# Gate and up of a feed-forward layer: pairs of token tiles as seven products of 256 columns, activations turned a pair later

### What does this kernel compute?

```python
def linear_dsv3(x, wq, w_scale):           # act_quant, then dequantise: 128-column blocks of x by their amax
    xq, xs = act_quant(x)
    xdq = (xq.reshape(T, K // BS, BS) * xs[:, :, None]).reshape(T, K)
    wdq = (wq.reshape(N // BS, BS, K // BS, BS) * w_scale[:, None, :, None]).reshape(N, K)
    return xdq @ wdq.T

g = linear_dsv3(xf, w1, w1_scale)          # [1024, 512] x [512, 1792]
u = linear_dsv3(xf, w3, w3_scale)
h = jax.nn.silu(g) * u
y = linear_dsv3(h, w2, w2_scale)           # [1024, 1792] x [1792, 512]

x = x + _layernorm(attention(_layernorm(x)))      # 1024 tokens, 32 heads, 8 key/value heads
x = x + _layernorm(feed_forward(_layernorm(x)))
```

### Which lines change?

In chunks 2 to 6, two token tiles are taken together. With the tiles' rows and the weights' inner dimension and columns (gate, up) each cut in two, the 2 x 2 block product becomes seven products, each 128 tokens by 256 columns over an inner length of 256, in banks of their own (two accumulate on another's bank). VectorE makes the four sums of token blocks once, in chunk 1, from an unsplit copy that ScalarE leaves for six of the tiles, and five sums of products for each pair. GpSimd makes four sums of weights a chunk; the scaling of weights goes from GpSimd to ScalarE. Turned activations are used a pair later, tokens are ordered by fours, so that a hidden block is stored in four parts and loaded by one DMA. The loops are written out.

```diff
+        FIRST_W, COPIED = 2, NT - 2
+        W_BANKS = {"P1": psT[:, 0, :], "P2": psT[:, 0, :], "P6": psT[:, 1, :], "P7": psS[:, 0, 0:BANK], "P5": psS[:, 0, BANK:S],
+                   "P4": psS[:, 1, 0:BANK], "P3": psS[:, 0, BANK:S]}
+        W_ORDER = ("P1", "P6", "P7", "P5", "P4", "P2", "P3")
+        W_SUMS = ("both", "three", "up_early", "gate_early", "up_late")
+        T_ORDER, HI_ORDER = ("T1", "T3", "T2", "T4"), ("B11", "B21", "B22", "T3", "T1", "T2", "T4", "D0", "D1")
+        HALF_ORDER = ("S3", "S1", "S2", "S4")
...
+        def raw_block(name):
+            return raw_up[:, 0 if name[1] == "1" else 2:2 if name[1] == "1" else KT, 0 if name[2] == "1" else CW:CW if name[2] == "1" else 2 * CW]
+
+        def t_sum_of(name):
+            return raw_block("B12") if name == "T3" else t_sums[name][:]
+
+        def weight_block(slot, name):
+            if name == "T1":
+                return [t[:, 0:2, CW:2 * CW] for t in up_w[slot]]
+            if name[0] == "T":
+                return [t[:, int(name[1]) - 2] for t in later[slot]]
+            return [t[:, 0 if name[1] == "1" else 2:2 if name[1] == "1" else KT, 0 if name[2] == "1" else CW:CW if name[2] == "1" else 2 * CW]
+                    for t in up_w[slot]]
+
+        def row_block(p, name):
+            i = LAST[2 * p + 1] if name[1] == "1" else LAST[2 * p]
+            if name[0] == "S":
+                return [t[:, HALF_ORDER.index(name), :, p * P:(p + 1) * P] for t in sT]
+            first_k = 0 if name[2] == "1" else 2
+            return [t[:, first_k:first_k + 2, i * P:(i + 1) * P] for t in xn1T]
...
                 sp.wait_ge(h_ready, n + 1)
-                sp.dma_start(h_scr[m % RING], hidden[:, m % RING, :]).then_inc(h_out[m % 2], 16)
+                sp.dma_start(h_scr[m % RING].rearrange("c p x -> p c x"),
...
-                for c in range(HG):
-                    sp.dma_start(hidden[c * SPAN:(c + 1) * SPAN, slot, :].rearrange("q (a x) -> q a x", a=HG),
-                                 h_scr[slot, :, c * CW // HG:(c + 1) * CW // HG].rearrange("(a q) x -> q a x", a=HG)
-                                 ).then_inc(h_in[slot], 16)
+                sp.dma_start(hidden[:, slot, :], h_scr[slot].rearrange("c (q a) x -> (c q) (a x)", a=HG)
+                             ).then_inc(h_in[slot], 16)
...
                 hidden_away(n, n)
-                hidden_back(n - 1, 16 * ((n - 1) // 2 + 1))
-            hidden_back(C * NT - LAST_TURNS - 1, 16 * ((C * NT - LAST_TURNS - 1) // 2 + 1))
+                if n <= FIRST_W * NT:
+                    hidden_back(n - 1, 16 * ((n - 1) // 2 + 1))
+                if n > FIRST_W * NT and n % 2:
+                    hidden_back(n - 1, 16 * ((n - 1) // 2 + 1))
+                    hidden_back(n, 16 * (n // 2 + 1))
+                if n == C * NT - LAST_TURNS - 1:
+                    hidden_back(n, 16 * (n // 2 + 1))
+                if i == 1 and FIRST_W <= c < C - 1:
+                    load_down(c + 1)
+                if i == KT + 1 and c < C - 2:
+                    load_up(c + 2)
...
+                a, b = {"T1": (raw_block("B12"), raw_block("B11")), "T3": (raw_block("B22"), raw_block("B12")),
+                        "T2": (raw_block("B22"), t_sum_of("T1")), "T4": (t_sum_of("T2"), raw_block("B21"))}[name]
+                nc.gpsimd.tensor_tensor(t_sum_of(name), a, b, ALU.subtract).then_inc(t_sum, 1)
...
+            POOL_WORK = {1: ("T1", "T3", "T2", "T4"), 3: ("B11", "B21", "B22", "T3"), 5: ("T1", "T2", "T4", "D0"), 7: ("D1",)}
...
-                nc.scalar.copy(tile_of(xn1T[0], LAST[i]),
-                               psT[:, i % 2, :].rearrange("p (a b) -> p a b", b=P)).then_inc(t_hi, 1)
+                by_fours = psT[:, i % 2, :].rearrange("p (k a q) -> p k q a", k=KT, a=HG)
+                nc.scalar.copy(tile_of(xn1T[0], LAST[i]).rearrange("p k (q a) -> p k q a", a=HG), by_fours).then_inc(t_hi, 1)
+                if i < COPIED:
+                    nc.scalar.copy(x32[i // 2][:, i % 2].rearrange("p k (q a) -> p k q a", a=HG), by_fours).then_inc(x32_made, 1)
...
+                for j in range(BANK // P):
+                    block_ = source[:, j * P:(j + 1) * P]
+                    last = nc.scalar.activation(block_, block_, ACT.Copy, scale=table[:, col + j:col + j + 1])
+                last.then_inc(piece_scaled, 1)
...
+            def hi_of_half(p):
+                act.wait_ge(half_made, 5 * p + 4)
+                sums = x32[p][:].rearrange("p e (n k) c -> p (e n) k c", k=2)
+                nc.scalar.copy(sT[0][:, :, :, p * P:(p + 1) * P], sums).then_inc(x32_made, 1)
+
+            def copy_first(n):
+                act.wait_ge(w_full, product_count(n, "P1"))
+                nc.scalar.copy(first[:], w_bank("P1")).then_inc(w_copied, 1)
+
+            def silu_early(n):
+                act.wait_ge(w_summed, sum_count(n, "gate_early"))
+                nc.scalar.activation(g_sb[:, n % 2, :], gate_early[:], ACT.Silu).then_inc(g_done, 1)
+
+            def silu_late(n):
+                act.wait_ge(w_full, product_count(n, "P2"))
+                nc.scalar.activation(g_sb[:, n % 2, :], w_bank("P2"), ACT.Silu).then_inc(g_done, 1)
...
+            ACT_WORK = {0: (0, 1), 1: (2, 3), 2: ("B11", "B21"), 3: ("B22", "T3"), 4: ("T1", "T2"), 5: ("T4", KT), 6: (KT + 1, "D0"),
+                        7: ("D1",)}
+
+            def prepare(c, i):
+                for name in ACT_WORK[i] if c < C else ():
+                    if isinstance(name, int):
+                        scale_piece(c, name)
+                    else:
+                        hi_of_weights(c, name)
...
+            for n in range(NT, 2 * NT):
                 silu_gate(n, n % 2)
-                if 1 <= n - (C - 2) * NT <= PIECES:
-                    hi_of_piece(C - 1, 0, n - (C - 2) * NT - 1)
-                s = n - LAG - 1 - (C - 1) * NT
-                if s >= 0:
-                    square_last(s)
-                if n < C * NT - 1:
-                    hi_of_hidden(n - LAG + 1, n - LAG + 1)
-                if s >= 1:
-                    norm_last(s - 1)
+                prepare(FIRST_W, n - NT)
+                if n % 2:
+                    hi_of_half(n // 2 - NT // 2)
+                hi_of_hidden(n - LAG + 1, n - LAG + 1)
+            for n in range(FIRST_W * NT, C * NT, 2):
+                c, i = n // NT, n % NT
+                copy_first(n)
+                if n > FIRST_W * NT:
+                    hi_of_hidden(n - LAG, n - LAG)
+                prepare(c + 1, i)
+                hi_of_hidden(n - LAG + 1, n - LAG + 1)
+                silu_early(n)
+                if n == C * NT - 2:
+                    hi_of_hidden(n - 2, n - 2)
+                silu_late(n + 1)
+                prepare(c + 1, i + 1)
+                if n == C * NT - 4:
+                    square_last(0)
             hi_of_last(C * NT - 3, 1)
...
+                ups = psS[:, slot, CW:2 * CW]
+                if n >= FIRST_W * NT:
+                    name, ups = ("up_late", up_late[:]) if n % 2 else ("up_early", up_early[:])
+                    dve.wait_ge(w_summed, sum_count(n, name))
+                nc.vector.tensor_tensor(h_sb[:, slot, :], ups, g_sb[:, slot, :], ALU.mult).then_inc(h_made, 1)
...
+            def half_sums(p):
+                (a21, a22), (a11, a12) = [[x32[p][:, e, 2 * k:2 * k + 2] for k in range(2)] for e in range(2)]
+                if 2 * p < COPIED:
+                    dve.wait_ge(x32_made, 2 * p + 2)
+                else:
+                    for e in range(2):
+                        hi, lo = (tile_of(t, LAST[2 * p + e]).bitcast(F32) for t in xn1T)
+                        link(nc.vector.tensor_tensor(x32[p][:, e], hi, lo, ALU.add))
+                nc.vector.tensor_tensor(a22, a21, a22, ALU.add).then_inc(half_made, 1)
+                nc.vector.tensor_tensor(a21, a11, a21, ALU.subtract).then_inc(half_made, 1)
+                dve.wait_ge(half_made, 5 * p + 1)
+                nc.vector.tensor_tensor(a11, a22, a11, ALU.subtract).then_inc(half_made, 1)
+                dve.wait_ge(half_made, 5 * p + 3)
+                nc.vector.tensor_tensor(a12, a12, a11, ALU.subtract).then_inc(half_made, 1)
+
+            def low_of_half(p):
+                hi, lo = (t[:, :, :, p * P:(p + 1) * P] for t in sT)
+                dve.wait_ge(x32_made, COPIED + p + 1)
+                lo_part(lo, x32[p][:].rearrange("p e (n k) c -> p (e n) k c", k=2), hi).then_inc(half_made, 1)
+
+            def sum_of_products(n, name):
+                if name == "both":
+                    dve.wait_ge(w_copied, pair_number(n) + 1)
+                    dve.wait_ge(w_full, product_count(n, "P6"))
+                    nc.vector.tensor_tensor(both[:], w_bank("P6"), first[:], ALU.add).then_inc(w_summed, 1)
+                elif name == "three":
+                    dve.wait_ge(w_full, product_count(n, "P7"))
+                    dve.wait_ge(w_summed, sum_count(n, "both"))
```

(177 more changed lines are left out.)

139 lines of the change are left out of this document (79 added, 60 removed).

### Where does the old version spend its time?

The page is one execution under the profiler, slowest core; times in us unless marked ns, Lnnn a source line. Parts: engine busy times, 40 slices in busy tenths (PEclk is TensorE's granted clock), DMA queues, the critical chain, the costliest instruction groups (busy, mean ns, idle before and its releaser), DMA issues.

```text
span 1109.5 us, 16613 instructions
## 1 busy us (share of the span) xinstructions
PE 1088.5 (98%) x5134; PEld 908.3 (82%) x5134; DVE 858.3 (77%) x1740; ACT 674.9 (61%) x1320; POOL 768.8 (69%) x765
## 2 busy tenths in 40 slices
PE   9999999999999999999999999999999999999997
PEld 7888888888888888888888888888887778888885
DVE  5635566667899899989999999997687966666666
ACT  6533233327989798888788898885677532222215
POOL 6844447537768878869799799787845755666635
PEclk9999999999999999999999999999999999999999
DMA  6444474455889899898998989984210133333422
GB/s 231 129 176 152 150 235 138 143 152 199 293 296 344 291 317 336 287 346 281 319 353 305 319 313 319 339 277 154 97 58 1 38 115 119 119 109 84 121 64 98
DMA packets 163537, 227.86 MB, mean 205 GB/s; under 512 B 37761, under 2 KB 126465, under 8 KB 158593
## 3 DMA queue, kind: packets, MB, share of 16 engines
q1 hardware_dynamic: 163456, 226.88, 60.9%
HBM read 130.50 MB, written 96.34 MB: 204 GB/s over the span
## 4 chain that ended last, share of the span: by engine, by line
PE 86%; DVE 5%; POOL 2%; ACT 2%; DMA 2%; issue 1%; POOLq 0%; DVEq 0%; SPq 0%
PE psS L1636 24%; PE psT L1636 16%; PE psOY L1636 16%; PE psOY L1773 15%; PE psOY L1788 14%; PE psT L1754 2%; DMA p_scr_long<-probs_long 1%; DVE y L1429 1%; DMA squares_long<-p_scr_long 1%; DVE oT_lo L1284 1%; ACT probs_long L1065 1%; PE psS L1648 0%; POOL x L893 0%; POOL qT_lo L687 0%; DVE squares_long L1371 0%
## 5 line engine op out<-in xcount | busy, mean ns | idle before, releaser
L1065 ACT ACTIVATE probs_long<-probs_long,negmax 128x896 f32<-128x896 f32 (+9 forms) x124 | 122.2, 987 | 6.4 <-DVE negmax L1352 6.0
L687 POOL TENSOR_TENSOR pT_lo<-squares_long,pT_hi 128x896 fp32r<-128x896 f32 (+3 forms) x47 | 108.2, 2309 | 25.2 <-ACT pT_hi L1060 25.0
L748 POOL TENSOR_SCALAR probs_short<-probs_short,rsum 128x256 f32<-128x256 f32 (+9 forms) x128 | 75.9, 605 | 47.9 <-DVE rsum L1359 47.7
L815 POOL TENSOR_SCALAR hidden<-mask,hr,hs 128x128 f32<-128x128 f32 x112 | 49.2, 449 | 85.2 <-DVE hr L1449 85.2
L1788 PE MATMUL psOY<-wd_hi,oT_hi 128*128 128x512 f32 x256 | 103.5, 404 | 2.2 <-DVE oT_lo L1284 1.8
L1371 DVE STREAM_TRANSPOSE squares_long<-squares_long 128x1792 f32<-128x1792 f32 (+3 forms) x54 | 101.6, 1882 | 0.9 <-DMA squares_long<-p_scr_long 0.9
L1114 ACT ACTIVATE mask<-psS 128x256 f32<-128x256 f32 x56 | 21.5, 383 | 130.8 <-PE psS L1636 130.8
L1788 PE MATMUL psOY<-wd_hi,oT_lo 128*128 128x512 f32 x256 | 100.2, 391 | 0.0
L1788 PE MATMUL psOY<-wd_lo,oT_hi 128*128 128x512 f32 x256 | 100.1, 391 | 0.0
L1636 PE MATMUL psS<-kT_hi,qT_hi 128*128 128x512 f32 (+5 forms) x280 | 98.2, 351 | 1.3 <-DVE negmax L1352 0.7
L748 POOL TENSOR_SCALAR probs_long<-probs_long,rsum 128x896 f32<-128x896 f32 (+9 forms) x70 | 74.6, 1068 | 33.2 <-DVE rsum L1359 32.9
(11 more groups left out here) (216 smaller groups left out, 3389.4 us busy)
## 6 DMA issues: line engine op xcount, KB each, us to landing
q_raw<-q_scr SPq DMA_DIRECT2D x64, 256.0 KB, 5.1
p_scr_long<-probs_long SPq DMA_DIRECT2D x14, 896.0 KB, 5.7
squares_long<-p_scr_long SPq DMA_DIRECT2D x14, 896.0 KB, 6.9
p_scr_long<-probs_long SPq DMA_DIRECT2D x12, 1024.0 KB, 6.0
squares_long<-p_scr_long SPq DMA_DIRECT2D x12, 1024.0 KB, 6.8
p_scr_long<-probs_long SPq DMA_DIRECT2D x14, 768.0 KB, 5.5
squares_long<-p_scr_long SPq DMA_DIRECT2D x14, 768.0 KB, 4.4
raw<-in_w_qk SPq DMA_DIRECT2D x10, 1024.0 KB, 6.3
```

What stands on the lines that cost most here:

```text
L687: return nc.gpsimd.tensor_tensor(dst, source, hi.bitcast(F32), ALU.subtract)
L748: nc.gpsimd.tensor_scalar(row, row, rsum[:, column(t, u)], 1.0, ALU.mult, ALU.mult).then_inc(p_ready[lane(t)], 1)
L815: last = nc.gpsimd.tensor_scalar(to, columns_of(h_sb[:, m % 2, b * P:(b + 1) * P], to), hr[:, m % 2, b:b + 1], hs[:, m % 2, b:b + 1], ALU. ...
L1065: nc.scalar.activation(row, row, ACT.Exp, bias=negmax[:, column(t, u)], scale=-1.0, accum_out=lsum[:, column(t, u)]).then_inc(e_done[lane( ...
```

### How fast was the old version?

| | |
|---|---|
| median of three runs | 1111.55 us (1110.86 to 1112.1) |
| the profiled execution: its time, its span | 1111.28 us, 1109.5 us |
| TensorE busy | 1088.5 us (98%) |
| VectorE, ScalarE, GpSimd busy | 858.3 (77%), 674.9 (61%), 768.8 us (69%) |
| chain that ended last, by engine | PE 86%, DVE 5%, POOL 2%, ACT 2%, DMA 2% |
| granted TensorE clock, mean | 0.998 |

### What happened to the run time?

Change in run time: +3.1%.

The changed kernel takes 1146.64 us (1144.37 to 1148.18 in four runs) beside 1111.82 us for the kernel before: 1.0312 times as long, with a 95% interval of 1.0293 to 1.0331. The profiled execution took 1144.37 us, the shortest of the four, so the profiles show 33.1 us of difference and not 34.8; its span is 1142.6.

A forecast was written before the change was run, and what follows sets the result against it. The prediction took TensorE to set the end of the feed-forward stage. 10 us saved, less 2.5 lost to VectorE and 4 outside the pairs, gave about 3.5 us faster: 1108 us, range 1101 to 1115.

The forecast's parts named there:

- 10 us saved by fewer TensorE columns: Feed-forward, twenty pairs in five of seven chunks: 42 smaller matmuls replace 24, a pair falls from 8.16 to about 7.65 us.
- 2.5 lost to VectorE: In the pairs, VectorE's five added sums and waiting take back 2 to 3 us of TensorE's saving.
- 4 lost outside the pairs: Copy of six turned tiles, token sums of chunk one, and a tail with two last tiles from one pair: 4 us together.
- 7.3 us of VectorE's work and 0.5 of waiting: Per pair: 5.2 us of present work plus 2.1 for five sums, and about 0.5 waiting; as long as TensorE's pair.
- weight preparation moves to engines with room: SiLU, loads and weight preparation were said to move to engines with room; no time was put on this.
- The SiLU wait: First product of a pair's hidden block waits behind its own gate sum and a SiLU of 0.38 us; about 0.5 waiting.
- the loss above all in the last chunk: VectorE's 2 to 3 us loss was placed mainly in the last chunk, where the closing sums also sit on VectorE.
- the terms given: TensorE's pair: 42 new matmuls take 4.9 us for 5.44, plus two down products (12 matmuls) of 2.72 us.
- The tail: Kernel's end: the last two tiles come out of one pair; TensorE already idles 7.3 us there; part of the 4 us.
- The way to the other side: VectorE and its waits need 8.3 us a pair, twenty pairs save nothing, 4 us remain: 1115 us; slower had chance 0.27.

### Why was the prediction wrong?

The forecast was 3.5 us faster, 1108 us, from 10 us saved by fewer TensorE columns, 2.5 lost to VectorE and 4 lost outside the pairs. Measured is 34.8 us slower, 1146.64 for 1111.82.

**The main cause: VectorE's work in a pair was priced by what its instructions took in the kernel before, where GpSimd hardly held them up.** The forecast gave a pair (two tiles of 128 tokens in one chunk) 7.3 us of VectorE's work and 0.5 of waiting, 7.7 to 7.8 in all. Where weights are prepared for the next chunk, a pair took 9.33 us: 7.98 of work and 1.3 of waiting. GpSimd's sums and low parts of weights, 1.3 to 1.5 us each with two SBUF operands, now fall on VectorE's subtraction that makes the low part of a hidden block: 0.92 us on average beside 0.40 before, up to 1.5. The down product waits for that part: 7.1 of the 9.7 us that TensorE was idle between 990 and 1080 us. With GpSimd's weight work cut in three chunks, their pairs fell to 8.33 us and the kernel by 12.1; with ScalarE's cut too, to 7.93 and the kernel by 17.3. So of 1.4 us a pair, 1.0 is GpSimd's weight work and 0.4 ScalarE's, by the order in which they were cut (ScalarE's cut alone gave 0.2).

The sum missed no instruction of VectorE. Some 1.1 us of the 7.98 is time in which an instruction was held up (0.5 in each of two low parts, 0.1 in a product of gate and up), and the 6.9 that is left is less than the 7.3 forecast; with both weight preparations cut, a pair held 6.8 us of VectorE's work. Nor was GpSimd late with its own part of the chain: VectorE's transposes, the first use of a hidden block that GpSimd has quantised, had no idle time in front of them between 990 and 1080 us.

The trace of the kernel before had a sign of it:

```profile
1042.56 1.33 DVE L1418 TENSOR_SCALAR hs<-hmax 128x2 f32<-128x2 f32 x1
1042.56 1.30 POOL L687 TENSOR_TENSOR up_lo<-raw_up,up_hi 128x512 fp32r<-128x512 f32 x1
```

Of 39 such operations of VectorE on 128 x 2 numbers between 920 and 1080 us, 33 took 0.17 us and six 0.41 to 1.33, each of the six beside a subtraction of GpSimd. TensorE, busy for 160.00 of these 160 us, lost nothing by it. None of the 40 low parts there met such a subtraction: in that order each stood right behind the reciprocal that GpSimd's quantisation of a block waits for, and that quantisation started 0.3 to 0.4 us after the low part had. The new order put the low part behind the transposes and the sums, and took that shelter away.

The forecast said that weight preparation moves to engines with room, and put nothing for it in the sum. The room was there (GpSimd 61.32 busy of 90 us), but busy shares do not show which of its instructions shut out VectorE's. Nor is it a matter of one instruction: with the turned block in PSUM the low part took 0.43 us and the kernel became only 5.7 us shorter, because the product of gate and up was held instead (0.57 to 0.89 us). And it is not the sums alone: with all five cut to 8 columns, the pairs still took 8.71 us.

**The waiting was put at 0.5 us a pair and was 1.3.** Here are VectorE's waits between 990 and 1080 us, 9.7 pairs, in the changed kernel (us in total, times, longest):

```profile
DVE hT_lo L1426 <- ACT hT_hi L1205: 5.2, 19, 1.0
DVE mask L1591 <- ACT mask L1252: 4.4, 9, 0.5
```

The SiLU wait was foreseen and has its size, 0.46 us a pair (4.4 / 9.7). The wait for the cast of the turned block, 0.54 a pair and up to 1.0 us behind eight scalings of ScalarE, was not in the sum. The 0.3 us that is left is many short gaps in front of other operations. The forecast looked for the loss above all in the last chunk; there, where no weights are prepared, pairs were the shortest (8.83, 7.97 and 7.95 us).

**TensorE's own saving was less than half of what was forecast.** A pair was to fall from 8.16 to 7.65 us (the terms given add up to 7.62). Where nothing holds it up it takes 7.93, so 20 pairs give 4.6 us and not 10. Matmuls of 256 columns start 0.120 us apart in a run of 36 and not 0.117 (0.13 us for 42), and the two down products between them took 2.88 us (1.49 and 1.39) for the 2.72 forecast: behind a run of 256 columns the second of the 512-column matmuls starts 0.34 us after the first.

**The work outside the pairs was put at 4 us and cost 14.** The tail is 2.7 of it: TensorE waited 1.9 us there for VectorE to empty a down bank. The stretch up to chunk 2 grew by 11.4 us, 3.0 of them ahead of the first product of chunk 1 and 8.4 in chunk 1. The changed kernel's timeline shows where:

```profile
860.31 3.10 DVE L1571 TENSOR_SCALAR y<-y,qr,qs 128x128 f32<-128x128 f32 x4
...
864.87 0.50 PE L2000 MATMUL psOY<-wd_hi,oT_hi 128*128 128x512 f32 x1 [2.41 <-DVE oT_lo L1426]
...
907.92 2.44 ACT L1218 ACTIVATE raw_up<-raw_up,s_up_b 128x128 f32<-128x128 f32 x8 [2.91 <-DMA raw_up<-in_w_up]
...
910.27 0.39 ACT L1205 CAST hT_hi<-hidden_turned 128x256 fp32r<-128x256 f32 x1
...
911.18 0.50 PE L1848 MATMUL psOY<-down_hi,hT_hi 128*128 128x512 f32 x1 [2.50 <-DVE hT_lo L1426]
...
915.55 1.34 DVE L1426 TENSOR_TENSOR sT_lo<-x,sT_hi 128x1024 fp32r<-128x1024 f32 x1
...
915.78 2.27 POOL L849 TENSOR_TENSOR sum_T<-raw_up 128x512 f32<-128x512 f32 x1
...
918.01 1.28 POOL L849 TENSOR_TENSOR raw_up<-raw_up 128x512 f32<-128x512 f32 x1
918.04 1.28 DVE L1560 TENSOR_SCALAR hs<-hmax 128x2 f32<-128x2 f32 x1
```

At 864.87 TensorE had waited 2.41 us for a low part of attention's output, which stood behind four scalings of VectorE that took 3.10 us for 1.90 in the kernel before; its granted clock was then 0.50, the lower level, from 866 to 868 us. Why the scalings took longer was not tried. In chunk 1 ScalarE, which now scales the weights, waited 2.91 us for their load and scaled for 2.44 ahead of a hidden block's cast; TensorE waited 2.5 us for it. And the low part of the token sums (915.55, two SBUF operands) held a sum of GpSimd for 2.27 us instead of 1.29; GpSimd's next sum (918.01) then held VectorE's scales of 128 x 2 numbers for 1.28. From 920 us to chunk 2 VectorE was full:

```profile
920.00:942.78 22.78, 19.00 (x78) 14.44 (x79) 22.30 (x41) 11.08 (x26) 19.50 (x19) 1.00 0.35 94
```

Two tiles took 10.2 us there, 2.0 more than before. Once in each two, the scales took 1.27 to 1.29 us (0.17 undisturbed) and a low part of a hidden block 1.37 (0.40), 2.1 us together. Putting the cast first in ScalarE's order moved the wait without removing it (82.75 us for 83.30 up to chunk 2). That the holding of VectorE makes up most of chunk 1's 8.4 us is argued from these rows; no run cut GpSimd's work in chunk 1, and none settled how the 11.4 us divide.

**The way to the other side was named but mis-sized.** It had VectorE and its waits at 8.3 us a pair and 1115 us; the pair was 9.33. (Beside 8.16 before, 8.3 would also have cost 3 us over twenty pairs, which that figure leaves out.) As an estimate, even with every pair at 7.93 us the kernel would stay slower, at about 1121 us by these terms (1111.82 plus 11.4 and 2.7, less 4.6).

### What carries over to other kernels?

Before an instruction of VectorE with two SBUF operands is given a duration, look at what GpSimd does at that time in the new order; the duration in the old trace holds only for the old neighbours, and GpSimd's idle share did not show it here. One SBUF operand is no protection either: the scales of a block read 128 x 2 numbers from SBUF and a constant, and were held as well. Rows of the old trace that are now and then longer than their like (1.33 us for 0.17) show the holding before it costs anything. Moving one operand to PSUM freed that one instruction and let the next one in line be held; taking GpSimd's work away gave about twice as much, and moving all such operands was not tried. Where TensorE was the bound, a saving of one eighth of the columns of gate and up was eaten by an engine that was 64% busy and got five more instructions a pair.

### What did the runs show of the hardware that was not expected?

The holding goes both ways, and lasts about as long as the instruction that got there first: VectorE's 0.40 us subtraction took 1.52 us and ended 0.28 us behind GpSimd's, and GpSimd's 1.29 us sum took 2.27 us when VectorE's 1.34 us subtraction had started 0.23 us earlier. An operation on 128 x 2 numbers with one SBUF operand, 0.17 us by itself, was held for 1.28 us. VectorE's transposes into a PSUM bank took 0.45 us beside 0.43 into SBUF.
